# A graph layer with a gated feed-forward: the slots of sorted edges in four parts, three of them summed between the edge chunks

## Chip, cores and metric

The kernel runs on one core of one Trainium2 chip. The metric is the device time of one execution in microseconds, as a median over several runs; lower is better.

## What is computed

A graph with N = 3125 nodes, D = 256 features and E = 53125 edges goes through a message-passing layer and then through a mixture of 8 experts:

```
xn = layernorm(x);  _x = xn @ W_down + b_down                  # N x 64
pair = _x[dst] * edge_attr_64 * edge_weight1                   # E x 64
agg0 = segment_sum(pair, src)                                  # N x 64
agg1, aggh = segment_sum(pair * sph[:, s], src)                # 3 and 5 planes
node = cat(_x*agg0 @ W_up0 + b, sum_s (_x*agg1 @ W_up1)^2, sum_s (_x*aggh @ W_uph)^2)
h = silu(layernorm(node @ W_n1 + b_n1) * g + b) @ W_n2 + b_n2 + xn;  x = x + h
H = gelu(layernorm(x) @ W1 + b1);  e = argmax(softmax(H @ Wg + bg))
out = x + prob[e] * (H @ Wd[e] + bd[e])
```

The edges arrive sorted by `dst`, so `_x[dst]` is nearly sequential; the sum goes by `src`, which is random.

## The kernel before, in words

**Edge stage.** The padded 53248 edges are 416 tiles of 128 (`TILES`), worked in 26 chunks of 16 tiles (`CHUNK`); a chunk has two halves of `STEP` = 8 tiles. The 3125 nodes lie in 200 buckets of W = 16 nodes; a node tile of 128 has 8 of them. Each edge gets a row of 74 floats (64 products, factor, 8 planes, place in the bucket) and is scattered to DRAM (`sorted_edges`) into its bucket's slots: first 128 rows a bucket for chunks 0 to 7, then 256 more for chunks 8 to 25. For chunk c:
- DVE makes 16 one-hots of the bucket pair (L1221) for chunk c + 1, TensorE multiplies them with a triangle of ones (`ranks`, `carry`, L831) into a bank of running counts, DVE picks each edge's rank from it (`places`, L1233 and L1238) and computes the row number (`edge_rows`, L1254 to L1264).
- SP loads a window of 128 rows of the table of `_x` and the edge attributes (L385, L377). TensorE spreads the target numbers (`spread`, L804), ACT turns them into a selection (`picks`, L601 and L605), TensorE gathers with it (`gather`, L853), DVE multiplies with the attributes into one of two record buffers (L1268). DVE and ACT write the other fields (L1249, L618), after the scatters of chunk c - 2 have landed.
- POOL scatters the 16 tiles with 16 indirect DMAs (L502), after waits for the rows of the chunk.

**Fused stage.** When all scatters have landed, SP loads the slots of a bucket pair (two DMAs, L436 and L437, ring of eight). DVE compares the place with 0..15 (L1350) and multiplies with the nine factors (L1354: 128 x 6 x 144), TensorE sums each pair with six matmuls of 144 columns (`sums`, L908), ACT copies two pairs to `agg` (L675). `stages` interleaves this, four pairs a node tile, with the node work, each step of it some tiles behind: `pairx` (L1369), `up` (L931), `squares`, `norms`, `n1` (L940), layer norm with POOL's roots (L523, L525), `silu`, `turn_h`, `n2`, `turn_x`, `lift` and `gate` (L967, L992), `gelu` (L708). Silu and Gelu need different tables of ACT, so both are loaded for each tile.

**Expert stage.** The tokens are sorted by expert through DRAM (`sorted_tokens`, zero-filled by L732) and go through W1 and the expert's Wd (L967, L1062). The change leaves it as it is.

Each engine has its own program, written out by hand in order; semaphores tie them together. In the edge stage most chunks are bodies of hardware loops. A float32 matmul shows as two records. What is around the edge stage's end is short:

```
act.dma_start(msrt..., zeros_m...).then_inc(s["zfill_m"], 16)     # L732, 8.5 MB
dve.tensor_tensor(res[:, :, :], res[:, :, :], bn2[:, :]..., ALU.add)   # L1338
```

Of the kernel before, what the change touches and what calls it, by code (L numbers as in the profile page):

```python
# [23 lines left out]
NB = NT * (L // W)  # L24
# [16 lines left out]
FIRST = 8  # L41
CAP1, CAP2 = L, 2 * L
ROWS1 = NB * CAP1
ROWS = ROWS1 + NB * CAP2
PIECE = NB * CAP2 // FIRST
# [6 lines left out]
RING = 8  # L52
RSQRT = float(0x5f3759df)
ZCOLS = 10 * REC
WORK = 10632
# [14 lines left out]
def gnn_moe(nc, x, src, dst, dst_row, dst_at, sph_b, sph_a, rbf, fac, w_down, b_down, w_up0, b_up0, w_up1, w_uph,  # L70
            w_n1, b_n1, ln_g, ln_b, w_n2, b_n2, w1, b1, wg, bg, wd, bd, out):
    ctx = ExitStack()
    with ctx:
# [14 lines left out]
        arena = sb("arena", [L, 20920])  # L88
        work = sb("work", [L, WORK])

        at = 0

        def early(n):
            nonlocal at
            at += n
            return arena[:, at - n:at]

        onehot = early(2 * CHUNK * NKP // 2).bitcast(BF16).rearrange("p (t k) -> p t k", k=NKP)
        rb = [early(CHUNK * P).rearrange("p (h t c) -> p h t c", h=2, c=P) for _ in range(2)]  # L100

        dsts = early(SUB).bitcast(I32)[0:NSUB, :]
# [1570 lines left out]
```

## Time and profile before

| | |
|---|---|
| median of 3 runs | 1240.87 us (1239.06 to 1242.21) |
| the profiled execution | 1241.4 us, span 1239.2 us |
| PE, DVE, POOL, ACT busy | 744.1, 634.0, 502.3, 420.1 us |
| POOL's scatters (L502) | 416, 415.5 us busy, mean 999 ns |
| mean granted TensorE clock | 0.805 |
| DMA | 124.08 MB, mean 100 GB/s |

### The profile page before, as it was taken

The numbers are of one execution on the slowest core, as the hardware profiler recorded it, in microseconds if no ns is written. First come the engines' busy times: TensorE is split into PE (matmuls) and PEld (weight loads), VectorE is DVE, ScalarE is ACT, GpSimd is POOL, SyncE is SP. The second block draws the span as 40 slices with busy tenths as digits, with TensorE's granted clock in tenths as the row PEclk, the third lists the DMA queues.
The fourth block names the chain that finished last, engine by engine and source line by source line (L and its number), as shares of the span: only waits on it lengthen the run. The fifth ranks groups of instructions, "written<-read, shape, count | busy, mean of one in ns | idle before, by whom it ended". The sixth has DMA issues, their size and how long they took to land.

```text
span 1239.2 us, 22847 instructions
## 1 busy us (share of the span) xinstructions
PE 744.1 (60%) x7026; PEld 614.2 (50%) x7027; DVE 634.0 (51%) x1674; ACT 420.1 (34%) x981; POOL 502.3 (41%) x538
## 2 busy tenths in 40 slices
PE   2655733223323232320178999999987029999996
PEld 1444422112212121210156888888876029999895
DVE  6788655436636463533199888888852301111111
ACT  2223321212122222210034666666665014444331
POOL 0177777777777777778301100001010431111111
PEclk9996765656766565665599999999999569999999
DMA  8775722142212121209963333333181231111110
GB/s 324 282 225 175 216 78 69 50 116 82 70 48 70 50 70 48 69 29 208 168 135 79 71 75 73 73 73 68 35 263 44 111 136 51 45 49 54 52 51 18
DMA packets 130190, 124.08 MB, mean 100 GB/s; under 512 B 55071, under 2 KB 102389, under 8 KB 129879
## 3 DMA queue, kind: packets, MB, share of 16 engines
q1 hardware_dynamic: 90967, 76.95, 22.3%
q10 hardware_dynamic: 22464, 20.88, 7.0%
q0 software_dynamic: 16704, 25.54, 6.3%
q8 instruction: 32, 0.52, 0.2%
q14 instruction: 23, 0.19, 0.1%
HBM read 64.34 MB, written 59.61 MB: 100 GB/s over the span
## 4 chain that ended last, share of the span: by engine, by line
PE 42%; POOL 25%; issue 18%; DVE 6%; DMA 4%; ACT 3%; POOLq 1%; ACTq 1%; SPq 0%; DVEq 0%
POOL sorted_edges L502 24%; PE bank L967 16%; PE bank L1062 8%; PE bank L908 7%; PE bank L940 3%; PE bank L931 2%; PE bank L960 2%; PE bank L769 1%; DMA sorted_edges<-work 1%; PE bank L992 1%; ACT work L708 1%; DMA pair_table_parts<-arena 1%; DMA arena<-in_dst_row 1%; DVE arena L1221 1%; POOLq L502 1%
## 5 line engine op out<-in xcount | busy, mean ns | idle before, releaser
L502 POOL DMA_INDIRECT sorted_edges<-work x416 | 415.5, 999 | 183.0 <-issue 181.5
L804 PE MATMUL bank<-arena,identb 52*128 52x512 bf16 x104 | 49.9, 578 | 296.3 <-ACT arena L601 282.4
L967 PE MATMUL bank<-work,w_sb 128*128 128x128 f32 x1728 | 212.4, 279 | 4.9 <-ACT work L741 2.9
L967 PEld LDWEIGHTS bank<-work,w_sb 128*128 128x128 f32 x1728 | 202.7, 193 | 15.8 <-issue 10.9
L708 ACT ACTIVATE work<-bank,b1c 128x128 f32<-128x128 f32 x432 | 119.9, 377 | 122.0 <-PE bank L967 121.8
L804 PEld LDWEIGHTS bank<-arena,identb 52*128 (+1 forms) x104 | 6.6, 105 | 306.9 <-issue 248.3
L523 POOL TENSOR_SCALAR v<-mv 128x2 f32<-128x2 f32 x27 | 10.4, 387 | 309.3 <-DVE mv L1410 262.0
L908 PE MATMUL bank<-work,arena 128*64 128x144 f32 x1200 | 97.4, 300 | 63.9 <-DVE work L1354 59.8
L1354 DVE TENSOR_TENSOR work<-arena 128x864 f32<-128x864 f32 x100 | 105.8, 1058 | 27.5 <-PE bank L908 21.2
L618 ACT ACTIVATE work<-work 128x16 f32 (+1 forms) x52 | 8.8, 223 | 317.2 <-DMA sorted_edges<-work 309.6
L908 PEld LDWEIGHTS bank<-work,arena 128*64 128x64 f32 x1200 | 71.6, 139 | 83.1 <-issue 82.6
L542 POOL DMA_INDIRECT out_x<-work,oix x29 | 28.5, 984 | 197.6 <-DVE work L1613 183.0
L1062 PE MATMUL bank<-arena,work 128*128 x464 | 104.8, 379 | 0.0
L1611 DVE TENSOR_TENSOR work<-bank,arena 128x256 f32<-128x256 f32 x29 | 12.3, 425 | 170.4 <-PE bank L1062 170.4
L1221 DVE TENSOR_SCALAR arena<-keys,arena 128x101 bf16<-128x101 bf16 x416 | 97.7, 337 | 0.0
L1062 PEld LDWEIGHTS bank<-arena,work 128*128 128x128 f32 x464 | 86.1, 190 | 10.5
L1249 DVE TENSOR_TENSOR work<-work 128x48 f32 (+3 forms) x52 | 10.1, 228 | 156.3 <-DMA sorted_edges<-work 156.3
L853 PEld LDWEIGHTS bank<-arena 128*128 128x128 bf16 x1248 | 61.3, 123 | 31.8 <-issue 30.6
L853 PE MATMUL bank<-arena 128*128 128x64 bf16 x1248 | 67.6, 230 | 1.0 <-DMA arena<-pair_table_parts 1.0
L601 ACT ACTIVATE arena<-bank,from_p 128x1024 bf16<-128x1024 f32 x52 | 57.8, 1112 | 27.5 <-PE bank L804 14.4
L675 ACT ACTIVATE arena<-bank 128x288 f32 (+1 forms) x50 | 21.9, 438 | 110.6 <-PE bank L908 110.6
L1233 DVE TENSOR_TENSOR work<-bank,arena 128x808 f32<-128x808 f32 x52 | 51.7, 995 | 14.3 <-PE bank L831 12.0
(187 smaller groups left out, 1176.2 us busy)
## 6 DMA issues: line engine op xcount, KB each, us to landing
sorted_edges<-arena SPq DMA_DIRECT2D x8, 1850.0 KB
arena<-sorted_edges SPq DMA_DIRECT2D x100, 148.0 KB, 2.4
arena<-in_edge_attr SPq DMA_DIRECT2D x26, 512.0 KB, 4.0
sorted_tokens<-zeros_m ACTq DMA_DIRECT2D x1, 8481.0 KB, 53.0
arena<-in_L_ffn_Wd SPq DMA_DIRECT2D x8, 1024.0 KB, 12.7
work<-sorted_tokens SPq DMA_DIRECT2D x29, 257.0 KB, 2.6
sorted_edges<-arena ACTq DMA_DIRECT2D x1, 7400.0 KB, 30.9
arena<-sorted_edges SPq DMA_DIRECT2D x100, 74.0 KB, 2.0
```

Source lines behind the costliest of these rows:

```text
L502: gp.indirect_dma_start(out=srt[:, :], out_offset=bass.IndirectOffsetOnAxis(ap=posi[par][:, c:c + 1], axis=0), in_=rec[par][:, c, :], in_o ...
L601: act.activation(away[n % 2], halves[:, :, :].rearrange("p b e -> p (b e)"), ACT.Abs, bias=from_p[:, :]).then_inc(s["abs_v"], 1)
L708: done = act.activation(out_[:, lo + m, :], ps[bank][:, m * L:(m + 1) * L], ACT.Gelu, bias=b1c[:, lo + m:lo + m + 1])
L804: done = nc.tensor.matmul(ps[1 + k][:, :], identb[:, bass.ds(h, 1)].broadcast_to([NSUB, L]), reld[:, k * 512:(k + 1) * 512], start=True, s ...
L853: done = nc.tensor.matmul(ps[5 + n % 2][:, t * P:(t + 1) * P], pick[n][:, t, :], xwin[n][:, j, :], start=(j == 0), stop=(j == 2))
L908: done = nc.tensor.matmul(ps[0][h * P:(h + 1) * P, o * BW:(o + 1) * BW], ring[j][:, h, c, 0:P], ohs[o][:, h * SLOTS + c, :, :].rearrange(" ...
L940: done = nc.tensor.matmul(ps[3][:, 0:D], node[par][:, k, :], wn1[:, k, :], start=(k == 0), stop=(k == 2))
L967: done = nc.tensor.matmul(out_[:, m * L:(m + 1) * L], w1_sb[:, k, (lo + m) * L:(lo + m + 1) * L], a[:, k, :], start=(k == 0), stop=(k == 1))
L1062: done = nc.tensor.matmul(ps[6 + par][:, 0:D], hh2[par][:, m, :], wd_sb[:, bass.ds(ex * (HID // L * D) + m * D, D)], start=(m == 0), stop= ...
L1221: done = dve.tensor_scalar(onehot[:, par * CHUNK + t, 0:NK], keys[:, :], pairf[:, bass.ds(c0 + t, 1)], val[:, bass.ds(c0 + t, 1)], ALU.is_ ...
L1233: dve.tensor_tensor(prod[:, cols, 0:NK], ps[0][:, 0:NK].unsqueeze(1).broadcast_to([L, STEP, NK]), own_, ALU.mult).then_inc(s["rank_read"], 1)
L1354: dve.tensor_tensor(ohs[o], oh6[o].unsqueeze(2).broadcast_to([L, 2 * SLOTS, PLANES, W]), slots[:, :, R_FAC:R_FAC + PLANES].unsqueeze(3).br ...
```

## The change

- **Four parts of slots.** Chunks 0-3, 4-9, 10-17 and 18-25 each scatter into a part of their own, with 80, 112, 128 and 128 rows a bucket; the counts start anew at each part. The rows of a node tile's eight buckets are interleaved (row = rank x 8 + bucket), so a partition of a load gets 8 rows in one piece of 2368 bytes.
- **Sums between chunks.** The sums of parts 0, 1 and 2 (75 `slot_sums`, one a part and node tile) are made after the rows of chunks 12 to 25: six a chunk for 12 to 17, seven for 18 and 19, four for 20 to 24, five for 25. SP loads them into a ring of three, which lies in the buffer of W1; DVE makes the products for eight buckets in one go (`slot_hot`), TensorE sums (`slot_sums`, eight matmuls), ACT copies parts 0 and 1 to `agg` (`copy_sums`), DVE adds part 2 (`slot_add`). The fused stage has one part left: one load, one product, eight matmuls a tile, and two adds on DVE (`add_last`) in the place of ACT's copies.
- **Rank one-hots on ACT.** For chunks 13 to 25 ACT makes them, as |v k - v b| and then relu(v - that), 32 activations a chunk.
- **Edge fields in one row.** Attributes, weight and both sets of planes come as rows of 73 floats; the overflow test is made once at the end.
- W1 is loaded after the last slot sum, the bias add L1338 is cut in 25 adds in chunks 6 to 11, the zero fill of `sorted_tokens` follows the W1 load, and all loops of the edge and the fused stage are written out.

The core of the diff:

```diff
-FIRST = 8
-CAP1, CAP2 = L, 2 * L
+PART_CHUNKS = (4, 6, 8, 8)
+CAPS = (80, 112, L, L)
+LATE = 12
+SUMS = [(p, t) for t in range(NT) for p in (0, 1)] + [(2, t) for t in range(NT)]
+DUE_AT = dict(zip(range(LATE, CHUNKS + 1), (0, 6, 12, 18, 24, 30, 36, 43, 50, 54, 58, 62, 66, 70, 75)))
+SL_RING = 3
-RING = 8
+RING = 3
...
+            def load_slots(n):
+                part, t = SUMS[n]
+                if n >= SL_RING:
+                    sp.wait_ge(s["sl_ps"], n - SL_RING + 1)
+                slots_landed(sp, max(part, 1))
+                row = ROW_AT[part] + t * TB * CAPS[part]
+                sp.dma_start(sl_ring[n % SL_RING][0:CAPS[part], :, :]..., srt[row:row + TB * CAPS[part], :]...)
...
+            def one_hots(c):
+                act.wait_ge(s["rank_done"], 2 * c - 1)
+                for t in range(CHUNK):
+                    col, k = c * CHUNK + t, (c - LATE - 1) * CHUNK + t
+                    if k >= 2:
+                        act.wait_ge(s["oh_v"], k - 1)
+                    act.activation(awayk[:, t % 2, 0:NK], nkeys[:, :], ACT.Abs, bias=pairf[...], scale=val[...])
+                    act.wait_ge(s["awayk_v"], k + 1)
+                    done = act.activation(onehot[...], awayk[:, t % 2, 0:NK], ACT.Relu, bias=val[...], scale=-1.0)
...
+            for c in range(LATE, CHUNKS):
+                fields(c)
+                if c + 1 < CHUNKS:
+                    picks(2 * c + 2)
+                    one_hots(c + 1)
+                    picks(2 * c + 3)
+                for n in due(c):
+                    copy_sums(n)
+            act.wait_ge(s["sl_ps"], len(SUMS))
+            act.dma_start(w1_sb[:, :, :], w1...).then_inc(s["ld_w1"], 16)
...
+            def slot_hot(n):
+                one, nine = hot_of(sl_ohs[n % 2], sl_oh6[n % 2], sl_ring[n % SL_RING], CAPS[SUMS[n][0]])
+                dve.wait_ge(ld_sl[n % SL_RING], 16 * (n // SL_RING) + 16)
+                dve.tensor_tensor(*one).then_inc(s["sl_oh"], 1)
+                dve.wait_ge(s["sl_oh"], n + 1)
+                if n >= 2:
+                    dve.wait_ge(s["sl_ps"], n - 1)
+                dve.tensor_tensor(*nine).then_inc(s["sl_ohs"], 1)
...
+            for c in range(LATE, CHUNKS):
+                places(c)
+                rows_of(c)
+                for n in due(c):
+                    slot_hot(n)
+                    if n:
+                        slot_add(n - 1)
...
-                stages(next_hot, (((1, pairx, 0),), (), ((3, norm_in, 5),), ((3, norm_out, 2), (2, norms, 0))), dve.Fori)
+                stages((((1, pairx, 0),), ((-1, hot, 0),), ((0, add_last(0), 0), (3, norm_in, 5)),
+                        ((3, norm_out, 2), (0, add_last(1), 0), (2, norms, 0))))
```

In what order things stand is seen best in the programs themselves. TensorE, a late chunk of the edge stage before (`ranks`, `spread`, `gather`, `carry`, twice):

```order
L831 MATMUL bank<-arena,lowb 128x101 x8
L804 MATMUL bank<-arena,identb 128x512 x2
L853 MATMUL bank<-arena 128x64 x24
L831 MATMUL bank<-arena,uppb 128x101 x8
L831 MATMUL bank<-arena,lowb 128x101 x8
```

TensorE now, chunk 12 after its first `ranks` (L848 with uppb is `carry`, with lowb `ranks`, L821 `spread`, L871 `gather`, L891 the slot sums, 6 x 8):

```order
L848 MATMUL bank<-arena,uppb 128x101 x8
L848 MATMUL bank<-arena,lowb 128x101 x8
L848 MATMUL bank<-arena,uppb 128x101 x8
L821 MATMUL bank<-arena,identb 128x512 x2
L871 MATMUL bank<-arena 128x64 x48
L821 MATMUL bank<-arena,identb 128x512 x2
L848 MATMUL bank<-arena,lowb 128x101 x8
L891 MATMUL bank<-recs,w_sb 64x144 x48
```

The first `ranks` of the next chunk, which needs the next chunk's one-hots, stands in front of this chunk's slot sums, and the next `carry` behind them. `spread` stands behind the second `carry`.

DVE before, the last chunk but one, from `places` to the products:

```order
L1233 TENSOR_TENSOR work<-bank,arena 128x8x101
L1238 TENSOR_REDUCE work<-work 128x8
L1249 TENSOR_TENSOR work<-work 128x16x3
L1249 TENSOR_TENSOR work<-work 128x16x5
L1254 TENSOR_TENSOR work<-work,arena 128x16
...
L1268 TENSOR_TENSOR work<-bank,arena 128x8x64 x2
```

DVE now, a chunk with sums of part 2 (L1286 and L1291 are `places`, L1311 and L1315 the fields and products, L1331 and L1335 `slot_hot`, L1345 `slot_add`):

```order
L1286 TENSOR_TENSOR work<-bank,arena 128x8x101
L1291 TENSOR_REDUCE work<-work 128x8
L1300 TENSOR_TENSOR work<-work,arena 128x16
...
L1311 TENSOR_TENSOR work<-arena 128x16x8
L1315 TENSOR_TENSOR work<-bank,arena 128x8x64 x2
L1331 TENSOR_TENSOR recs<-w_sb,iota_w 128x128
L1335 TENSOR_TENSOR recs<-recs,w_sb 128x8x144
L1345 TENSOR_TENSOR arena<-arena,bank 128x288 x2
```

The products of the slots stand behind the chunk's own rows and in front of the next chunk's `places`; an add of part 2 stands behind each product.

## Rows read from the trace of the kernel before

**Rows 1.** The page's part 4, chain that ended last: the line by engine and line.
```profile
POOL sorted_edges L502 24%; PE bank L967 16%; PE bank L1062 8%; PE bank L908 7%; PE bank L940 3%; PE bank L931 2%; PE bank L960 2%; PE bank L769 1%; DMA sorted_edges<-work 1%; PE bank L992 1%; ACT work L708 1%; DMA pair_table_parts<-arena 1
```

**Rows 2.** Timeline, POOL: start us, us, line, op, tiles [idle before].
```profile
304.70 0.98 POOL L502 DMA_INDIRECT sorted_edges<-work  x1 [0.31 <-issue]
...
450.60 0.98 POOL L502 DMA_INDIRECT sorted_edges<-work  x1 [0.30 <-issue]
...
600.43 0.98 POOL L502 DMA_INDIRECT sorted_edges<-work  x1 [0.30 <-issue]
```

**Rows 3.** Timeline, all engines, one chunk of the edge stage.
```profile
451.69 0.34 ACT L618 ACTIVATE work<-work 128x16 f32 x2 [15.59 <-DMA sorted_edges<-work]
...
451.95 1.11 ACT L601 ACTIVATE arena<-bank,from_p 128x1024 bf16<-128x1024 f32 x1
...
453.09 1.06 ACT L605 ACTIVATE arena<-arena 128x1024 bf16<-128x1024 bf16 x1
...
455.42 0.87 PE L831 MATMUL bank<-arena,uppb 128*128 128x101 bf16 x8
...
456.90 1.03 PE L804 MATMUL bank<-arena,identb 52*128 52x512 bf16 x2
...
459.21 0.54 PE L831 MATMUL bank<-arena,lowb 128*128 128x101 bf16 x8
...
460.56 1.00 DVE L1233 TENSOR_TENSOR work<-bank,arena 128x808 f32<-128x808 f32 x1
```

**Rows 4.** Timeline, DVE and POOL at DVE's long sum.
```profile
561.51 6.86 DVE L1338 TENSOR_TENSOR recs<-recs,bn 128x6400 f32<-128x6400 f32 x1
561.51 0.98 POOL L502 DMA_INDIRECT sorted_edges<-work  x1 [0.30 <-issue]
...
562.80 6.42 POOL L502 DMA_INDIRECT sorted_edges<-work  x1 [0.31 <-issue]
```

**Rows 5.** Timeline, DVE and POOL at a shorter sum.
```profile
116.97 0.69 DVE L1204 TENSOR_TENSOR arena<-arena 128x512 f32<-128x512 f32 x1
...
117.21 1.31 POOL L502 DMA_INDIRECT sorted_edges<-work  x1 [0.92 <-issue]
```

**Rows 6.** Groups by line, 692 to 894 us: xcount, busy us, mean ns, idle before.
```profile
L1354 DVE TENSOR_TENSOR work<-arena 128x864 f32<-128x864 f32 x65 | 68.8, 1058 | 22.0 <-PE bank L908 16.7
...
L908 PE MATMUL bank<-work,arena 128*64 128x144 f32 x770 | 61.5, 295 | 0.0
...
L1350 DVE TENSOR_TENSOR arena<-arena,iota_w 128x96 f32<-128x96 f32 x64 | 16.1, 251 | 0.0
L675 ACT ACTIVATE arena<-bank 128x288 f32 (+1 forms) x32 | 14.3, 448 | 26.2 <-PE bank L908 26.2
...
L1388 DVE TENSOR_TENSOR work<-bank,bn 128x256 f32<-128x256 f32 x16 | 6.8, 425 | 6.1 <-PE bank L940 6.1
...
L704 ACT ACTIVATE g<-bank 128x128 f32<-128x128 f32 x16 | 4.4, 277 | 14.5 <-PE bank L992 14.5
```

**Rows 7.** Timeline, PE, a step of the fused stage without sums.
```profile
912.71 2.05 PE L967 MATMUL bank<-work,w_sb 128*128 128x128 f32 x16
...
921.25 1.53 PE L940 MATMUL bank<-wn,work 128*128 128x256 f32 x6 [1.04 <-ACT work L683]
...
923.29 2.05 PE L967 MATMUL bank<-work,w_sb 128*128 128x128 f32 x16
```

**Rows 8.** Timeline, ACT's queue, SP's queue and PE between the stages.
```profile
556.39 0.62 ACTq L732 DMA_DIRECT2D sorted_tokens<-zeros_m  x1
...
609.72 0.40 SPq L436 DMA_DIRECT2D arena<-sorted_edges  x1
...
614.43 3.15 PE L908 MATMUL bank<-work,arena 128*64 128x144 f32 x24 [52.15 <-DVE work L1354]
```

**Rows 9.** The page's part 6, a load of the fused stage: xcount, KB, us.
```profile
arena<-sorted_edges SPq DMA_DIRECT2D x100, 148.0 KB, 2.4
```

**Rows 10.** Windows, 300 to 550 us: busy of each engine, PE clock, DMA.
```profile
300.00:550.00 250.00, 78.07 (x1038) 55.82 (x1038) 120.84 (x356) 55.70 (x72) 188.54 (x193) 0.61 0.19 56
```

More of the change, by code:

```diff
@@ L87, in gnn_moe @@
         res = recs[:, :, D:2 * D]
-        arena = sb("arena", [L, 20920])
+        arena = sb("arena", [L, ARENA])
         work = sb("work", [L, WORK])
[L92 to L102, printed above, removed]
@@ L217, in gnn_moe @@
+        lg = take_work(NT * NE).rearrange("p (t e) -> p t e", e=NE)
+        yo = [take_work(D) for _ in range(2)]
+        assert where_at <= at_zeros
+        none = sb("none", [1, NK])
+        identb = sb("identb", [NSUB, NSUB], BF16)
+        from_p, first = sb("from_p", [L, 1]), sb("first", [L, 1])
+        nkeys = sb("nkeys", [L, NK], BF16)
         xT = sb("xT", [L, PAIRS, W])
@@ new lines, in _, with load_last, fused @@
+            slots_landed(sp, PARTS - 1)
+            def load_last(t):
+                if t >= RING:
+                    sp.wait_ge(s["agg_ps"], 4 * (t - RING + 1))
+                row = ROW_AT[PARTS - 1] + t * TB * L
+                sp.dma_start(ring[t % RING].rearrange("p b r -> p (b r)"),
+                             srt[row:row + TB * L, :].rearrange("(p b) r -> p (b r)", b=TB)).then_inc(ld_ring[t % RING], 16)
+            def fused():
+                for t in range(NT):
+                    load_last(t)
@@ L451, in general @@
                         spill_rows(h, t)
-            choose(sp, lambda: buckets(sp, load_bucket), general)
+            choose(sp, fused, general)
             sp.wait_ge(s["nx_ready"], NT)
@@ L882, in _ @@
             spread(2 * AHEAD + 1)
-            with pe.Fori(AHEAD // 2, FIRST // 2) as i:
-                for par in range(2):
-                    chunk(i, par)
-            nc.tensor.matmul(rank, onesf[0:1, :], none[:, :], start=True, stop=True)
-            with pe.Fori(FIRST // 2, CHUNKS // 2 - 1) as i:
-                for par in range(2):
-                    chunk(i, par)
-            chunk(CHUNKS // 2 - 1, 0)
-            chunk(CHUNKS // 2 - 1, 1, last=True)
-            pe.wait_ge(s["pt_sb"], XBATCH)
@@ L1271, in add_x, with slot_add @@
+            def slot_add(n):
+                part, t = SUMS[n]
+                if part == 2:
+                    dve.wait_ge(s["sl_ps"], n + 1)
+                    dve.wait_ge(s["sl_cp"], t + 1)
+                    for k in range(2):
+                        row = agg[:, 4 * t + 2 * k:4 * t + 2 * k + 2, :, :].rearrange("p q s w -> p (q s w)")
+                        dve.tensor_tensor(row, row, ps[3 + k][:, 0:2 * BW], ALU.add).then_inc(s["sl_add"], 1)
             def add_x(t):
-                row = res[:, bass.ds(t, 1), :].rearrange("p a d -> p (a d)")
```

803 lines of the change are left out of this document (420 added, 383 removed).

## The prediction

> **What bounds the kernel now.** I read the chain that ended last first: POOL's scatter holds 24% of the span and four TensorE lines most of the rest [rows 1]. So there are stages with different owners. The timeline of POOL shows the edge stage: chunk 12's first scatter starts at 304.70, chunk 19's at 450.60, the last of all at 600.43, each 0.98 us long with 0.30 of issue in front [rows 2]. That is 1.29 us each, 20.6 us for the 16 of a chunk. One chunk on the other engines [rows 3] shows that they wait for it: ACT stood idle 15.59 us until a scatter had landed, 1.1 us after POOL began the next chunk at 450.60 [rows 2, 3]. So the rows of a chunk are ready about 17 us before POOL wants them. In the fused stage the groups by line [rows 6] show TensorE without idle time (L908: 0.0 of waiting) over 202 us, in which L1388 ran 16 times: 12.63 us for a node tile, and TensorE is the owner. What is moved here goes from the fused stage, where it costs TensorE time, to chunks 12 to 25, where all engines but POOL have gaps.
>
> **Edge stage, POOL itself.** POOL still issues 416 scatters at 1.29 us. DVE's new products (L1335: 128 x 1152, both inputs in SBUF) cost it something. The trace has the pattern: while the 6.86 us sum of L1338 ran, a scatter took 6.42 instead of 0.98 us [rows 4], and beside the 0.69 us L1204 one took 1.31 [rows 5]. In both it ended as if it had got its first access, some 0.12 us after its start, only when DVE ended: 568.37 + 0.86 = 569.2, and 117.66 + 0.86 = 118.5. A product of 1152 elements takes 1.36 us, from 1.058 for 864 [rows 6]; it begins to block some 0.15 us after its start, since the scatter that started together with L1338 was not held [rows 4]. A hold of 1.2 us on a scatter of 1.29 costs 0.56 us if it falls at random, 0.46 in a row of products at 1.75 us each. I take 0.45, for 75 products 34 us; ends 0 and 75 x 1.2 = 90. L1338's own 5.4 us go, since its work is cut into 25 short adds. The Trainium skill, SBUF — State Buffer, section Who interferes with whom, says that a `tensor_tensor` takes only the read half of the shared ports and that descriptor generation needs the write half, so that it does not stall such DMAs (it marks this as inferred). By that rule the term is 0 and not 34, the forecast, which the loop below sets, stays as it is, and rival A ends where B does; the 6.42 us row speaks against it.
>
> **Edge stage, the loop through the other engines.** From chunk 12 on, one chunk hands over to the next through one serial loop (order rows above): DVE's second rank product, TensorE's `carry`, `spread`, ACT's `picks`, ACT's 16 one-hots of the next chunk, TensorE's `ranks`, the slot sums queued behind them, `carry` and `ranks` again, DVE's product. Its terms for a chunk with six sums:
> - carry 0.54 and spread, 1.03 at half clock, so 0.6 at full: 1.2 with hand-overs [rows 3];
> - picks: 1.11 + 1.06 and a 0.03 gap: 2.2 [rows 3];
> - one-hots: ACT has no 101-column row; 16 columns pass in 0.34 for two, 128 in 0.277 [rows 3, 6]. I take 0.27. A pair is 0.27, the dependent gap of 0.03 and 0.27 less the 0.1 that a next start overlaps: 0.47, times 16, 7.5 to 7.7 (ends 16 x 0.34 = 5.4 and 16 x 0.6 = 9.6);
> - ranks after ACT's long turn, at half clock: 0.87 [rows 3]. Up to here 12.0.
> - six sums. A sum is 16 matmul records: 2.1 us at half clock (3.15 for 24 after an idle stretch [rows 8]), 1.3 at full (61.5 / 770 x 16 [rows 6]). Counted from the end of ranks: sums 1 and 2, already fed, end at 2.1 and 4.2. ACT's copy of the pair (0.45 x 2, overlapped) ends at 5.0, sum 3 at 6.3. The ring has three buffers, a load takes 2.6 us (2.4 for 148 KB [rows 9], these are 189 to 303 KB): load 4 is issued at 2.1, load 5 at 4.2, load 6 at 6.3, which lands at 8.95. The compare (0.3, from 0.251 for 96 elements) and the product 6 end at 10.65, sum 6 at 12.0. Carry and ranks 1.1, DVE's product 1.0 [rows 3]: 14.2.
>
> That is 26.5 us with 0.3 of hand-overs; 28.3 with seven sums. With four sums of the third part each sum waits for DVE's add to `agg` (2 x 0.47, from 0.425 for 256 [rows 6]): 12.1 after ranks, 24.4 in all. POOL needs 20.6 plus 1.8 to 3.2 of port waits. So the loop is the slower one, and the 17 us of lead are used up. Chunk 12's rows are ready at 286 (304.7 less 1 for an earlier start, less 17.8), chunk 13's 28 later (the loop, and 1.5 more since ACT begins it only with a landing), chunk 25's after five loops of 26.5, two of 28.3 and five of 24.4 (311 us): 625. POOL adds 22: last scatter ends at 647, before 601.4. **Edge stage +46.** With full clock everywhere and ACT at its lower end it is +25 or less, and then POOL's own path sets it: 303.7 + 288.4 + 34 + 3 = 629, **+28**.
>
> The earlier start: part 0's zero fill shrinks from 128 to 80 rows a bucket and three loads of edge fields go; the first scatter waits for DVE and the table anyway. I take 1 us, ends 0 and 6. One `edge_rows` load of 584 KB for 512 costs nothing, a chunk's 20 us cover it. The clears are in more pieces and lie earlier than their waits. The unrolled loops cost nothing that the trace shows. The 10 adds of a chunk in 6 to 11 (about 0.45 us each) fall into DVE's idle half.
>
> **Between the stages.** Now the 8.5 MB zero fill is issued at 556.39 and runs 53 us, the last scatter lands with it, and the first load goes at 609.72, 8.3 us after POOL's end [rows 8]. It moves behind the last slot sum and the W1 load, to about 3 us before POOL's end: less backlog in front of the last scatter (3 to 4 us), but the first tile loads run beside the fill. I take -3, ends -6 and +5.
>
> **Fused stage.** TensorE's sums fall from 48 records a tile to 16: 32 x 0.08 = 2.56 us, so TensorE alone would need 10.1. But a step of this pipeline without any sums, at its end, lasted 10.58 us (912.71 to 923.29), with TensorE waiting 1.04 for ACT's squares [rows 7]: a loop n1, turn_h, ACT's copy, Gelu, Silu with its table loads, Gelu, squares. The sums that remain fill its gaps; 10.7 a tile. DVE drops four products and compares (4 x 1.26) and gains 1.7 + 2 x 0.47: about 8, plus a wait for POOL's roots that no product covers any more, still under 10.7. 16 steady tiles save 1.93 each, 31; the nine of the ramp about 2 each (DVE issued four products ahead of each tile), 17. **-48**, ends -30 (11.4 a tile) and -60 (10.1).
>
> **Sum.** +46 - 3 - 48 = -5. The profiled execution took 1241.4 us (span 1239.2), the median of the runs is 1240.87, half a microsecond less. **Forecast 1236 us.** A measurement here tells 0.3%, 3.7 us, from no change.
>
> **Rivals.**
> A: the loop is shorter than POOL's path, and the port waits alone lengthen the edge stage. For it: ACT's one-hots may stream better than 0.47, full clock once TensorE is busier. Against: six sums behind a serial ACT turn. 1241.4 + 28 - 3 - 48 = 1218.
> B: neither loop nor ports hold POOL; scatters stay at 1.29 us throughout. The edge stage gains 1 + 5.4: 1241.4 - 6 - 3 - 48 = 1184. Against it stands the 6.42 us scatter. This is the end to which the skill's rule on the shared ports (SBUF — State Buffer) would lead.
> C, slower: TensorE stays at half clock through the slot sums, since each burst follows a pause of 6 to 8 us (the granted clock of this stage has a mean of 0.61 now [rows 10], and the burst at 614.43 ran its first 24 records at half rate [rows 8]). Then a sum is 2.1 throughout: 30 us a chunk with six, 32.5 with seven, 27 with four: the stage grows by 85, the whole by 34: 1275. It decides early: a loop only 0.4 us longer than my 26.5 cancels the gain of 5, 0.7 us makes it slower.
> D: the change doesn't do its work, because a bucket's part overflows and the general path runs. 200 buckets get 41, 61, 82 rows on average in parts of 80, 112 and 128: under 1 in 100, and milliseconds if so.
>
> **How the numbers follow.** Forecast case 46 in 100, its own range 1222 to 1252; A 20, B 4, C with all loops well above mine 30. Faster: A, B and 22 of my case, 0.46. Within 0.3%: 0.14. Slower: C and 10 of my case, 0.40. The range leaves out B and the ends of A and C: 1210 to 1272.
>
> **What would show it.** After chunk 12 POOL's idle time in front of a chunk's first scatter grows to 3 to 6 us with DVE as releaser (loop), or single scatters last 1.2 to 2.2 us (ports). ACT's 32 one-hot activations of a chunk take 7.5 us. Chunk 25's last scatter ends near 647. The fused tiles come every 10.7 us with short TensorE waits for ACT. I am wrong if POOL's chunks stay at 20.6, if they exceed 28, or if fused tiles take over 11.5.

## The result and the profile after

The changed kernel takes 1357.04 us in the median of four executions (1354.83 to 1358.52). Beside the kernel before that is a ratio of 1.092, 95% interval 1.090 to 1.095: **slower by 9%**, where 1236 us and a range of 1210 to 1272 were forecast. The profiled execution has a span of 1353.0 us, 113.8 more than before. Three moments divide it:

| | before | after | difference | forecast |
|---|---|---|---|---|
| last scatter ends | 601.4 | 739.7 | +138.3 | +46 |
| from there to the first compare of the fused stage | 11.6 | 21.1 | +9.5 | -3 |
| from that compare to the end | 626.2 | 592.3 | -34.0 | -48 |

The loss lies in the edge stage. POOL's timeline, at the first chunk that is late and at one in the middle (start us, us, line, op, idle before):

```profile
325.60 0.98 POOL L501 DMA_INDIRECT sorted_edges<-work  x1 [0.30 <-DVE work L1315]
...
357.83 1.86 POOL L501 DMA_INDIRECT sorted_edges<-work  x1 [4.65 <-DVE work L1315]
...
459.90 1.87 POOL L501 DMA_INDIRECT sorted_edges<-work  x1 [11.51 <-DVE work L1315]
...
478.42 1.58 POOL L501 DMA_INDIRECT sorted_edges<-work  x1 [0.30 <-issue]
...
482.14 0.98 POOL L501 DMA_INDIRECT sorted_edges<-work  x1 [0.31 <-issue]
493.42 1.81 POOL L501 DMA_INDIRECT sorted_edges<-work  x1 [10.30 <-DVE work L1315]
```

Before, nearly every scatter had 0.30 us in front of it and took 0.98 [rows 2]. Now POOL stands idle in front of a chunk's first scatter from chunk 14 on, 4.65 us at first, 11.51 and 10.30 at chunks 17 and 18, 14.7 at the most, until DVE's product (L1315) has the rows; and single scatters take 1.2 to 2.1 us. The same as groups by line over chunks 12 to 25, the last figures being the idle time and what ended it:

```profile
L501 POOL DMA_INDIRECT sorted_edges<-work x227 | 265.0, 1168 | 171.9 <-DVE work L1315 104.3 <-issue 67.6
```

104 us of waiting for DVE, and a mean of 1168 ns. What held DVE back stands in TensorE's groups by line, 330 to 700 us:

```profile
L891 PE MATMUL bank<-recs,w_sb 80*64 80x144 f32 (+2 forms) x976 | 119.9, 427 | 29.3 <-ACT arena L633 14.4 <-DVE arena L1345 12.5 <-DVE recs L1335 2.4
...
L848 PE MATMUL bank<-arena,lowb 128*128 128x101 bf16 x184 | 19.0, 277 | 136.3 <-ACTq L625 136.3
```

`ranks` (L848 with lowb) waited 136 us for ACT's queue, in 11 loops, 12.4 each: by far the longest of TensorE's waits, beside 29 in front of the sums. (In a twelfth loop of this window the wait, 11.9 us, is booked on another matmul, L856.) One loop whole, from ACT's timeline:

```profile
457.27 1.06 ACT L596 ACTIVATE arena<-arena 128x1024 bf16<-128x1024 bf16 x1
458.24 0.46 ACT L619 ACTIVATE arena<-nkeys,arena 128x101 bf16<-128x101 bf16 x1
458.73 0.38 ACT L622 ACTIVATE arena<-arena 128x101 bf16<-128x101 bf16 x1
...
459.01 0.46 ACT L619 ACTIVATE arena<-nkeys,arena 128x101 bf16<-128x101 bf16 x1
...
470.37 0.38 ACT L622 ACTIVATE arena<-arena 128x101 bf16<-128x101 bf16 x1
470.92 1.11 ACT L592 ACTIVATE arena<-bank,from_p 128x1024 bf16<-128x1024 f32 x1 [0.17 <-ACT arena L622]
472.07 1.06 ACT L596 ACTIVATE arena<-arena 128x1024 bf16<-128x1024 bf16 x1
476.47 0.71 ACT L633 ACTIVATE arena<-bank 128x288 f32<-128x288 f32 x2 [3.34 <-PE bank L891]
...
486.66 0.71 ACT L633 ACTIVATE arena<-bank 128x288 f32<-128x288 f32 x2 [4.42 <-PE bank L891]
...
490.31 1.11 ACT L592 ACTIVATE arena<-bank,from_p 128x1024 bf16<-128x1024 f32 x1 [2.72 <-PE bank L821]
...
492.42 0.46 ACT L619 ACTIVATE arena<-nkeys,arena 128x101 bf16<-128x101 bf16 x1
```

and TensorE's:

```profile
471.52 0.86 PE L848 MATMUL bank<-arena,lowb 128*128 128x101 bf16 x8
472.31 4.11 PE L891 MATMUL bank<-recs,w_sb 80*64 80x144 f32 x32
477.32 4.17 PE L891 MATMUL bank<-recs,w_sb 80*64 80x144 f32 x32 [0.90 <-ACT arena L633]
482.38 4.24 PE L891 MATMUL bank<-recs,w_sb 80*64 80x144 f32 x32 [0.89 <-ACT arena L633]
486.55 0.86 PE L848 MATMUL bank<-arena,uppb 128*128 128x101 bf16 x8
487.21 0.88 PE L848 MATMUL bank<-arena,lowb 128*128 128x101 bf16 x8
489.19 0.55 PE L848 MATMUL bank<-arena,uppb 128*128 128x101 bf16 x8 [1.09 <-DVE work L1286]
489.67 0.60 PE L821 MATMUL bank<-arena,identb 52*128 52x512 bf16 x2
```

A pair of one-hots comes every 0.77 us (458.24, 459.01), the 16 take from 458.24 to 470.75, and only then `ranks` runs. The six sums stand behind it from 472.31 to 486.62: 2.1 us each, with 0.90 in front of the second and of the third pair of them, where ACT copies. `carry`, `ranks`, `carry` and `spread` follow to 490.3, ACT's picks to 492.4, and the next one-hots begin at 492.42, **34.2 us** after those of the chunk before. Of the 75 sums 64 took over 2 us and eight under 1.3: TensorE had half clock in nearly all of them.

The place between the stages, in the chain that ended last (start us, us, what):

```profile
738.68 11.12 DMA sorted_edges<-work
...
750.66 10.08 DMA arena<-sorted_edges
```

The last scatter took 11.12 us to land, where 8.10 had stood before, and the first slot load 10.08, where such a load took 2.4 [rows 9]. And a fused step, by DVE's product with `xT` (L1463):

```profile
933.34 0.74 DVE L1463 TENSOR_TENSOR arena<-arena,xT 128x576 f32<-128x576 f32 x1
...
944.30 0.76 DVE L1463 TENSOR_TENSOR arena<-arena,xT 128x576 f32<-128x576 f32 x1
```

10.96 us a tile, where it was 12.63 [rows 6]. TensorE is still the owner: its groups over 851 to 1026 us show no wait above 2.5 us.

```profile
L1012 PE MATMUL bank<-work,w_sb 128*128 128x128 f32 x515 | 66.2, 282 | 0.0
...
L954 PE MATMUL bank<-arena 128*64 128x144 f32 x248 | 28.9, 312 | 0.0
...
L985 PE MATMUL bank<-wn,work 128*128 128x256 f32 x96 | 24.5, 392 | 2.5 <-ACT arena L700 0.6
```

### The profile page after: what moved, and what is told of

Read it like the earlier page. It is cut to its first block, busy times and chain, and to the rows that moved or that the text cites. A ratio compares the mean times of both kernels' runs of the same rounds, so it can differ in the third digit from the quotient of the medians.

```text
span 1353.0 us, 21915 instructions
## 1 busy us (share of the span) xinstructions
PE 850.4 (63%) x7430; PEld 697.2 (52%) x7431; DVE 659.9 (49%) x1524; ACT 574.8 (42%) x1397; POOL 538.6 (40%) x538
## 4 chain that ended last, share of the span: by engine, by line
PE 48%; ACT 17%; issue 12%; DVE 10%; POOL 8%; DMA 5%; POOLq 0%; SPq 0%; ACTq 0%; DVEq 0%
PE bank L1012 14%; PE bank L891 9%; POOL sorted_edges L501 7%; PE bank L1109 7%; ACT arena L622 6%; ACT arena L619 6%; PE bank L848 3%; PE bank L985 3%; PE bank L976 2%; PE bank L954 2%; DVE work L1286 2%; DMA arena<-sorted_edges 2%; PE bank L1005 2%; DMA sorted_edges<-work 1%; ACT arena L592 1%
## 5 line engine op out<-in xcount | busy, mean ns | idle before, releaser
L891 PE MATMUL bank<-recs,w_sb 112*64 112x144 f32 (+2 forms) x1200 | 150.1, 431 | 42.6 <-DVE arena L1345 23.2
L725 ACT ACTIVATE arena<-bank,b1c 128x128 f32<-128x128 f32 x432 | 119.9, 377 | 123.5 <-PE bank L1012 123.2
L891 PEld LDWEIGHTS bank<-recs,w_sb 112*64 112x64 f32 (+2 forms) x1200 | 126.1, 213 | 62.6 <-issue 61.9
L1335 DVE TENSOR_TENSOR recs<-recs,w_sb 80x1152 f32<-80x1152 f32 (+1 forms) x75 | 101.8, 1358 | 81.1 <-PE bank L891 79.0
L848 PE MATMUL bank<-arena,lowb 128*128 128x101 bf16 x416 | 42.5, 274 | 152.0 <-ACTq L625 148.8
L848 PEld LDWEIGHTS bank<-arena,lowb 128*128 128x128 bf16 x416 | 33.8, 135 | 162.4 <-ACTq L625 155.2
L821 PE MATMUL bank<-arena,identb 52*128 52x512 bf16 x104 | 41.1, 485 | 111.2 <-ACT arena L592 97.4
L1109 PE MATMUL bank<-arena 128*128 x464 | 104.8, 380 | 0.0
L619 ACT ACTIVATE arena<-nkeys,arena 128x101 bf16<-128x101 bf16 x208 | 95.3, 458 | 0.0
L1109 PEld LDWEIGHTS bank<-arena 128*128 128x128 f32 x464 | 86.2, 191 | 10.4
L622 ACT ACTIVATE arena<-arena 128x101 bf16<-128x101 bf16 x208 | 79.4, 382 | 6.8
L954 PE MATMUL bank<-arena 128*64 128x144 f32 x400 | 50.2, 339 | 36.9 <-DVE arena L1449 24.1
L848 PE MATMUL bank<-arena,uppb 128*128 128x101 bf16 x416 | 40.5, 266 | 50.6 <-DVE work L1286 50.6
L1286 DVE TENSOR_TENSOR work<-bank,arena 128x808 f32<-128x808 f32 x52 | 51.7, 993 | 35.0 <-PE bank L848 34.9
L821 PEld LDWEIGHTS bank<-arena,identb 52*128 52x128 bf16 x104 | 6.2, 100 | 120.3 <-ACT arena L592 103.6
## 6 DMA issues: line engine op xcount, KB each, us to landing
arena<-in_L_ffn_Wd SPq DMA_DIRECT2D x8, 1024.0 KB, 12.5
```

The costliest lines, as they stand in the source:

```text
L619: act.activation(awayk[:, t % 2, 0:NK], nkeys[:, :], ACT.Abs, bias=pairf[:, col:col + 1], scale=val[:, col:col + 1]).then_inc(s["awayk_v"], 1)
L622: done = act.activation(onehot[:, c % 2 * CHUNK + t, 0:NK], awayk[:, t % 2, 0:NK], ACT.Relu, bias=val[:, col:col + 1], scale=-1.0).then_in ...
L725: done = act.activation(out_[:, lo + m, :], ps[bank][:, m * L:(m + 1) * L], ACT.Gelu, bias=b1c[:, lo + m:lo + m + 1])
L848: done = nc.tensor.matmul(rank, m[:, :], onehot[:, par * CHUNK + k * STEP + t, 0:NK], start=False, stop=True, skip_group_check=True)
L891: done = nc.tensor.matmul(ps[3 + q // 2][h * P:(h + 1) * P, q % 2 * BW:(q % 2 + 1) * BW], sl_ring[n % SL_RING][0:CAPS[part], b, 0:P], sl_o ...
L954: done = nc.tensor.matmul(ps[0][h * P:(h + 1) * P, q % 2 * BW:(q % 2 + 1) * BW], ring[t % RING][:, b, 0:P], ohs[par][:, b, :, :].rearrange ...
```

## The experiments

Theory L says that the serial loop through ACT and TensorE sets the pace and each of its terms counts in full. Theory P says that DVE's products hold POOL, M that the slot loads crowd the DMA engines, F that the zero fill holds up what stands between the stages. Each ratio is against runs of the kernel before on the same chip. The chips differ: the kernel before took 1239.3 us on one and 1249.5 on another, so runs from different chips are better compared by their ratios than by their times.

**e1: the one-hots back on DVE.**

```diff
-                par, ahead = c % 2, c < LATE
+                par, ahead = c % 2, c + 1 < CHUNKS
...
                     picks(2 * c + 2)
-                    one_hots(c + 1)
                     picks(2 * c + 3)
...
```

> One part of the change is undone: DVE makes the rank one-hots of chunks 13 to 25, as it does for the earlier ones, beside its rank products. The trace of the change shows from chunk 14 on one chunk every 28 to 38 us, and for chunk 17 to 18 a loop of 34.1 us: ACT's one-hots 12.5, ranks 1.5, six slot sums 14.3, carry, ranks, carry and spread 3.7, picks 2.1. Theory L (the loop sets the pace, and each of its terms counts in full): without the one-hots the loop is 21.6, POOL's own path (20.3 plus 2 to 3 us of held scatters) takes over at 23 to 24 us a chunk, the last scatter ends at 645 to 660 instead of 739.7, the whole at 1262 (1250 to 1285). Theory P (DVE's products hold POOL, and the waits follow from that): DVE has 4 us more a chunk, nothing gets shorter, 1350 to 1365. Theory M (the slot loads crowd the DMA engines, so rows and scatters come late): unchanged, 1350 to 1360.

1250.76 us, ratio 1.0073 (1.0054 to 1.0093), last scatter at 638.3. POOL's groups by line for chunks 12 to 25:

```profile
L501 POOL DMA_INDIRECT sorted_edges<-work x227 | 262.4, 1156 | 73.0 <-issue 72.1 <-DVE work L1314 0.3 <-DVE work L1305 0.3
```

The wait for DVE is gone, the idle time is the 0.30 us of issue alone, and 106 us of the 116 lost are back. What stays in the edge stage is the mean of 1156 ns. L holds, M falls (the slot loads are all there), and P is no more than the remaining 37 us of the edge stage. The last scatter ended 7 us earlier than the 645 to 660 expected.

**e2: hardly any product.**

```diff
-                dve.tensor_tensor(*nine).then_inc(s["sl_ohs"], 1)
+                dve.tensor_tensor(*[v[:, 0:1] if k < 3 else v for k, v in enumerate(nine)]).then_inc(s["sl_ohs"], 1)
```

> Leaves work out: of each slot product of the edge stage only one of the eight buckets is made (144 elements instead of 1152), so the sums of the first three parts run over old contents; all else stays. Theory L: the six sums are TensorE's 2.1 us each and ACT's copy of 0.9 between pairs, DVE's product is not among the waits, so the loop stays at 33 to 34 us, while POOL's long scatters (1.2 to 1.9 us, some 3 us a chunk) return to 0.98: the last scatter ends at 735 to 740, the whole takes 1345 to 1357. Theory P: POOL goes back to 20.6 us a chunk, last scatter near 601, the whole near 1220. Theory M: as theory L.

1323.68 us, last scatter at 716.8: seven of the eight buckets of each product are left out, so the sums are of old contents; the scatters are back at 0.99 us on average and the kernel is still 6.6% slower than before, so P is not the cause. But my figure missed by 21 us. The last scatter came 23 us earlier than in the change, and the sum phases were shorter: 12.1 us in the first five loops against 13.8 to 15.3. One of the later loops in TensorE's timeline:

```profile
455.82 0.75 PE L856 MATMUL bank<-none,onesf 1*128 1x101 f32 x2 [12.62 <-ACTq L625]
...
457.29 4.11 PE L891 MATMUL bank<-recs,w_sb 80*64 80x144 f32 x32
462.30 4.11 PE L891 MATMUL bank<-recs,w_sb 80*64 80x144 f32 x32 [0.90 <-ACT arena L633]
467.30 4.11 PE L891 MATMUL bank<-recs,w_sb 80*64 80x144 f32 x32 [0.89 <-ACT arena L633]
```

This loop has half clock and its sums take what they took in the change. Of all sums 19 instead of 8 took the time of full clock here (under 1.3 us), among them three of the four in each of chunks 22 to 24, where four sums took 8.8 us instead of 10.8 to 11.8. The rows of chunk 25 were ready 19 us earlier than in the change (695.4 against 714.8), and 15 us of that are shorter sum phases, most of it by the clock: in the change TensorE waited only 3.2 us in all for slot products. Why the clock was better here was not found out.

**e3: all sums behind chunk 25.** `DUE_AT` is `(0,) * 14 + (75,)`.

> All 75 slot sums stand behind chunk 25 instead of 4 to 7 behind each chunk; the same work, and ACT still makes the late one-hots. Theory L: without sums the loop is 34.1 less 14.3, 19.8 us, below POOL's 20.6, so the last scatter ends at 597 to 605. The 75 sums then stand alone: 2.1 to 2.7 us each at half clock with copies, adds and loads, 160 to 200 us from about 585, and the fused stage begins behind them: the whole 1340 to 1400. Theory P: the same end of the scatters, since the products are gone from POOL's time too. If ACT's turn were enough to be late by itself, the chunks would come every 22 us or more and the last scatter after 620.

1387.71 us, ratio 1.117. The last scatter ended at 605.9, a us beyond the 597 to 605 expected, and POOL never waited between chunks: with ACT's one-hots alone the loop is hidden, but only just. It came to 21.2 us, not to the 19.9 that 34.2 less 14.3 gives, and the lead of the rows over POOL shrank from 17.1 us at chunk 12 to 12.5 at chunk 25. It takes both parts of the change together to be late. The sums then stood alone:

```profile
620.00:700.00 80.00, 64.39 (x496) 55.83 (x496) 51.72 (x67) 10.68 (x30) 0.00 (x0) 0.50 0.33 93
700.00:790.00 90.00, 50.89 (x370) 41.07 (x370) 57.88 (x107) 0.00 (x0) 0.00 (x0) 0.50 0.41 108
```

The granted clock (the third figure from the end) was 0.50 in both windows, and a sum of the third part came every 3.19 us with 2.19 of TensorE and 1.00 of waiting for DVE's add. Three of the 75 sums took 1.20 us, the last of them at 618; from 622 to 773 us, where TensorE did nothing but sums, the clock stayed at half.

**e4: the same work in another order.**

```diff
                     spread(2 * c + 3)
-                    ranks(c + 1, 0)
                 for n in due(c):
                     slot_sums(n)
+                if c + 1 < CHUNKS:
+                    ranks(c + 1, 0)
...
+                copies = [n for n in due(c - 1) if SUMS[n][0] == 1]
                 for t in range(CHUNK):
+                    if t in (5, 10, 15) and copies:
+                        copy_sums(copies.pop(0))
...
```

> The same work in another order: TensorE makes the slot sums of a chunk ahead of the next chunk's ranks, while ACT makes the one-hots, and ACT's copies of the sums stand between its one-hots (after the 5th, 10th and 15th) instead of behind them. Theory L: the sums (14.3) run beside ACT's turn (12.5 plus three copies of 0.75), so the loop is 15 + 2.1 + 1.5 + 3.7 = 22 us, about POOL's own 23 to 24: the last scatter ends at 645 to 665, the whole takes 1265 (1250 to 1290). Theory P: the products still hold POOL, 1345 to 1360. Theory M: the same loads in less time, no better than now, 1350 to 1370.

1273.13 us, ratio 1.0249 (1.0205 to 1.0294), last scatter at 657.5. Not an instruction less, and 84 us are back: the price was the order. Both times lie in the expected ranges, but the loop came to 27 us with six sums, not 22; POOL waits before chunks 17 to 20, some 4 us each. Most of the 5 us is ACT's turn, which took 18.8 us and not 15, because the copies that now stand between its one-hots wait for their sums, 4.4 us in this loop (ACT's timeline):

```profile
407.01 0.71 ACT L636 ACTIVATE arena<-bank 128x288 f32<-128x288 f32 x2 [2.76 <-PE bank L894]
...
412.88 0.71 ACT L636 ACTIVATE arena<-bank 128x288 f32<-128x288 f32 x2 [1.27 <-PE bank L894]
```

Another part is that DVE's rank product comes later behind the slot products (TensorE waits for it some 2.2 us a loop instead of 1.1).

**e5: the small one-hot in PSUM.**

```diff
-                one, nine = hot_of(sl_ohs[n % 2], sl_oh6[n % 2], sl_ring[n % SL_RING], CAPS[SUMS[n][0]])
+                one, nine = hot_of(sl_ohs[n % 2], ps[7][:, n % 2 * TB * W:(n % 2 + 1) * TB * W]..., sl_ring[n % SL_RING], ...)
```

> The changed kernel with one difference: the small one-hot of a slot (128 columns, L1331) is written to a free PSUM bank, so that the product (L1335) reads one input from PSUM and one from SBUF. In the traces of the change and of e1 scatters whose access fell inside a product took 1.55 to 1.63 us on average (66 and 71 of them), those inside products or adds with one PSUM input 0.98 (37 and 66 of them). Theory P (two SBUF inputs hold POOL): scatters at 0.98 throughout, the chunks' own 23.3 us go to 20.5; the loop stays 33 us with six sums since it waits for ACT and TensorE, so the last scatter ends at 715 to 735 (e2, with hardly any product at all: 716.8) and the whole takes 1325 to 1350. If what held the scatters is the product's work and not its ports, they stay at 1.6 and the whole at 1357.

1349.55 us, 7 us less than the change, at the upper end of what was expected; the last scatter ends at 737.1, 2 us beyond it. The same operation in the change, with its two inputs in SBUF, and here, with one in PSUM (timelines of POOL and DVE):

```profile
474.62 1.35 DVE L1335 TENSOR_TENSOR recs<-recs,w_sb 80x1152 f32<-80x1152 f32 x1 [10.08 <-PE bank L891]
475.05 1.78 POOL L501 DMA_INDIRECT sorted_edges<-work  x1 [0.30 <-issue]
```

```profile
476.02 1.35 DVE L1335 TENSOR_TENSOR recs<-bank,w_sb 80x1152 f32<-80x1152 f32 x1 [9.99 <-PE bank L891]
476.73 0.98 POOL L501 DMA_INDIRECT sorted_edges<-work  x1 [0.31 <-issue]
```

The scatter that starts 0.4 us after the product is held to 1.78 us in the one and takes 0.98 in the other. Over the stage the mean of those that fell inside a product goes from 1626 to 1063 ns. So the inputs are what holds POOL. The six scatters that were still held over 1.5 us bear it out:

```profile
359.23 1.87 POOL L501 DMA_INDIRECT sorted_edges<-work  x1 [12.05 <-DVE work L1315]
359.96 0.29 DVE L1331 TENSOR_TENSOR bank<-w_sb,iota_w 112x128 f32<-112x128 f32 x1
```

Each started inside a product that the compare of the next slots (L1331, both inputs still in SBUF) followed with no gap, and each ended 0.85 us after the end of that compare. Other scatters in the same place took 0.98; what parts the two was not found out. In a product that was followed by an operation with an input in PSUM none was held.

And it is worth 7 us only, of which 2.6 lie in the edge stage, since the time that POOL gains is waited for the loop. The wait for DVE grew from 104 to 139 us.

**e6: e1 and e5 together.**

> e1 and e5 together: DVE makes the late one-hots, and the slot one-hot lies in PSUM. In e1 POOL never waits between chunks (0.30 us everywhere after chunk 12), so its 37 us over the kernel before are all held scatters (L1334: 71 scatters, 40.7 us over 0.98). Without them the last scatter ends at 600 to 608, and the whole takes 1250.8 less 34: 1213 to 1220. If another wait stands close behind the held scatters (DVE has some 21 us of work in a chunk of 20.6), chunks come every 21 to 22.5 us, the last scatter ends at 612 to 630, and the whole takes 1225 to 1243.

1230.28 us, ratio **0.989** (0.987 to 0.991): 1.1% less than the kernel before. The last scatter ended at 618.1, the second of the two cases expected:

```profile
L501 POOL DMA_INDIRECT sorted_edges<-work x226 | 227.4, 1006 | 86.8 <-issue 69.2 <-DVE work L1314 16.1 <-ACT work L609 0.9
...
464.29 0.98 POOL L501 DMA_INDIRECT sorted_edges<-work  x1 [5.53 <-DVE work L1314]
...
491.10 0.98 POOL L501 DMA_INDIRECT sorted_edges<-work  x1 [6.52 <-DVE work L1314]
```

The mean is down to 1006 ns, and the second limit shows: before chunks 19 and 20, behind chunks 18 and 19 with seven sums each, POOL waits 5.53 and 6.52 us. Their loops are 26.8 us, those with six 22.7 to 24.2.

**e7: the zero fill earlier,** in ACT's program at chunk 23, on top of e6.

> e6 with the 8.5 MB zero fill of sorted_tokens issued by ACT at chunk 23 instead of behind the last slot sum. In the change the fill is issued at 737.49, 2.2 us before the last scatter ends, and the first slot load of the fused stage lands at 760.76, 21 us after that scatter, where the kernel before took 11.6. Theory F (the fill takes the DMA engines from the first loads): the stretch falls to 10 to 12 us and the ramp's tiles come with less delay: 8 to 13 us less than e6. If the fill delays the last chunks' loads and scatters by as much, 0 to 3 less.

1236.39 us, ratio 0.9944 (0.9922 to 0.9965), 6 us more than e6: neither of the two cases expected. The first compare came 7.9 us after the last scatter (15.6 in e6), but the fill fell on the loads of the last chunks:

```profile
589.20 0.98 POOL L501 DMA_INDIRECT sorted_edges<-work  x1 [10.87 <-DVE work L1315]
...
605.25 0.30 DVE L1331 TENSOR_TENSOR bank<-w_sb,iota_w 128x128 f32<-128x128 f32 x1 [8.12 <-DMA w_sb<-sorted_edges]
```

POOL waited 10.87 and 6.80 us before chunks 24 and 25, and a slot load held DVE for 8.12.

**e8: the kernel before with L1338 in 25 pieces.**

```diff
-            dve.tensor_tensor(res[:, :, :], res[:, :, :], bn2[:, :].unsqueeze(1).broadcast_to([L, NT, D]), ALU.add)
+            for t_ in range(NT):
+                dve.tensor_tensor(res[:, t_, :], res[:, t_, :], bn2[:, :], ALU.add)
```

> The kernel before with its single 6.86 us sum (L1338) cut into 25 of 0.42 us, nothing else. The one scatter of 6.42 us goes, and the last scatter ends at 596 to 598 instead of 601.4. But the fill issued at 556.39 ends at about 609, and the first slot load of the fused stage was issued at 609.72: if that load waits for the fill, the gain ends there and the time is that of before within 0.2% (1241 to 1244). If it hung on the last scatter alone, 1236 to 1238.

1244.38 us, ratio 1.0001 (0.9987 to 1.0015): no change. The last scatter ended at 595.5, 5.9 us earlier (596 to 598 was expected), and the first compare came at 613.08, where it was 612.97. The gain ends in front of that load, as expected if it waits for the fill.

**e9: the changed kernel with the fill in the fused stage,** ahead of ACT's squares of tile 8.

```diff
+            def squares_fill(t, par):
+                if t == 8:
+                    fill_tokens()
+                squares(t, par)
...
```

> The changed kernel with the 8.5 MB zero fill of sorted_tokens issued in the fused stage, ahead of ACT's squares of tile 8, where the DMA share was 0.11 in the trace of the change; it is needed only behind the stage. Theory F (the fill, issued 2.2 us before the last scatter ended, holds back the first slot loads): from the last scatter (739.7 in the change) to the first compare (760.76) 8 to 12 us instead of 21, the tile loads of the ramp no longer 9.9 us each, and the end 12 to 17 us earlier: 1340 to 1345. If the 21 us hang on the landing of the last scatters and the branch, nothing changes: 1355 to 1358.

1336.90 us, ratio 1.0787 (1.0748 to 1.0826), 20 us less than the change, or 17 by the two ratios. The chain at the same place:

```profile
737.82 2.23 DMA sorted_edges<-work
```

The last scatter lands in 2.23 us instead of 11.12, and the first compare comes 6.1 us behind it, where 8 to 12 were expected. F holds: this fill cost 15 us between the stages and 2 in the ramp; another 1.6 lie behind the fused stage, and for them no cause is shown.

**e10: e6 with the fill there.**

> e6 with the same place of the fill. In e6 the last scatter ended at 618.1 and the first compare of the fused stage stood at 633.8 after waiting for its load, and tiles of the ramp came late too. e7 had shown 7.9 us from scatter to compare, but paid 18 us in the last chunks' loads. Theory F: both are avoided, 1230.3 less 8 to 14: 1216 to 1222. Otherwise 1228 to 1232.

1213.73 us, ratio **0.979** (0.976 to 0.982), the lowest median of all. It lies 2 us under the range expected, on a chip where the kernel before was 5 us faster than on that of e6. The last scatter ends at 615.6, the compare comes at 622.2.

**e11: e10 with the sums spread more evenly,** `DUE_AT` (0, 6, 12, 18, 24, 30, 36, 42, 47, 52, 57, 62, 66, 70, 75).

> e10 with the 75 sums spread more evenly: no chunk has seven (before: two of them), two more go behind chunks 20 to 23 (five each instead of four). In e6 POOL waited before chunks 18 to 20, 1.7, 5.5 and 6.5 us, the last two behind the chunks with seven sums, and 0.7 to 1.3 before chunks 21, 23, 24 behind four sums of the third part. Theory L: a seventh sum costs its 2.2 to 3 us in the loop, so 4 to 6 us go there; five sums with parts of both kinds cost 2 us each over the four where the loop is at POOL's 20.6, so up to 6 come back: 1213 to 1222, within 4 us of e10. If the spread decided the waits alone, 10 to 14 less than e10.

1215.54 us, ratio 0.9792 (0.9754 to 0.9829), the same as e10. The waits of 4.5 and 7.6 us before chunks 19 and 20 went down to 2.4 and 0.3, and 2.4 to 4.9 us came before chunks 18, 21, 22 and 23. Within the 0.3% that can be told apart here, what the sums cost is their number and not their spread.

**e12: half of the late one-hots on DVE.**

```diff
+                    elif k and c + 1 < CHUNKS:
+                        one_hots(c + 1, k).then_inc(s["oh_d"], 1)
...
-                for t in range(CHUNK):
-                    col, k = c * CHUNK + t, (c - LATE - 1) * CHUNK + t
+                for t in range(STEP):
+                    col, k = c * CHUNK + t, (c - LATE - 1) * STEP + t
...
```

> The changed kernel with the late one-hots shared: ACT makes those of a chunk's first eight tiles, DVE those of the other eight. It asks whether ACT's turn counts one for one in the loop. Theory L: a pair of activations costs 0.78 us in the trace of the change, so the loop of 34.1 us loses 8 x 0.78 = 6.2 us and becomes 27.9; the loops of 28 to 31 us come down to POOL's own 23 to 24. Twelve loops, 65 to 75 us: the last scatter ends at 665 to 675 and the whole takes 1285 (1275 to 1298). If ACT's turn is late only behind another wait, such as the ranks or the copies of the sums, so that taking half of it off buys little, it stays above 1320; e1, without ACT's one-hots, took 1250.8.

1287.56 us, ratio 1.0315 (1.025 to 1.0379), last scatter at 666.7: both inside what L gave. ACT's turn went from 12.5 to 6.3 us, and the loop with six sums from 34.2 to 27.3; it counts at least one for one:

```profile
L849 PE MATMUL bank<-arena,lowb 128*128 128x101 bf16 x184 | 19.9, 285 | 60.2 <-ACTq L626 60.2
```

`ranks` waits 60 us in place of 136.

## Why the prediction was wrong

**The loop as owner was right, its length was not.** The prediction named the loop, its members and their order, and measured it stands just so. It put 26.5 us on a loop with six sums; it is 34.2. The rows of chunk 25 were to be ready at 625 from 286; they were at 714.8 from 288.1. That is 87.7 us over 13 loops, 6.75 each, and nearly the whole miss of the edge stage (92). The lead of 17 us that I gave the rows was 14.7 in the kernel before (chunk 19's rows were ready at 435.9, POOL came at 450.60), but in the change chunk 12's rows were only 2 us later than I had put them. Two terms carry the miss:

- **ACT's one-hots: the step that failed.** I took 0.47 us a pair, with ends of 0.34 and 0.60, from a row of 16 columns and one of 128 [rows 3, 6]. The pair takes 0.77: the first activation 0.46, the second 0.38 [ACT's timeline above], with its start 0.49 behind the first. 12.4 us a chunk instead of 7.6, 4.8 more in each of 13 loops: 62 us. It lay outside my own ends. Neither row had what these have: a scale and a bias that are both read from memory, per partition. A nearer row stood on the page of the kernel before, Gelu's activation with a bias from memory:

```profile
L708 ACT ACTIVATE work<-bank,b1c 128x128 f32<-128x128 f32 x432 | 119.9, 377 | 122.0 <-PE bank L967 121.8
```

It takes 0.377 us where the copy of as many columns takes 0.277 [rows 6]. Put into my sum, it gives an estimate of 0.38 + 0.03 + 0.38 - 0.1 = 0.69 us a pair, 11.0 a chunk, beyond my upper end of 9.6. Whether the operands or the function make the difference no run shows. e12 shows that ACT's turn counts in full in the loop, and e1 that nearly all of the lost time comes back without it.
- **The slot sums: the term of rival C.** I let the clock rise after two sums. It stayed at half in 64 of 75, so six took 14.2 us and not 12.0, four 11.7 at the end and not 10.0. That is some 25 us over the stage. Rival C had 30 us a loop for this reason; with the one-hots' 4.8 it would have been right to a us. C alone (1275) was not enough, the two errors had to come together.

**The port waits: right, and worth little here.** The products hold POOL as said: 66 scatters beside them lost 42 us in the change and some 75 lost 41 in e1, for a term of 34 with ends 0 and 90. In the change the loop hides nearly all of it (e5: 7 us). In e1 no loop hides it, and e6 had 20 us back; a second limit, the loop with seven sums, keeps most of the rest. Rival A's last scatter, at 629, was at 638.3 in e1. The Trainium skill, SBUF — State Buffer, section Who interferes with whom, says of a DVE instruction with two SBUF inputs that it contends with a GpSimd instruction that reads SBUF, and of one with at most one, outside the 2-port modes, that it does not: by that rule e5 and e6 come out as they did. The note in that section which I weighed, that `tensor_tensor` does not stall descriptor generation, marked as inferred, does not hold for this scatter: 1.78 against 0.98 us. Rival B, which rested on it, fell.

**L1338's 5.4 us** go, as e8 shows (5.9), but in the kernel before they were worth nothing.

**Between the stages: wrong sign.** I gave -3 with ends of -6 and +5, and it was +9.5. I had seen that the first loads would run beside the fill, and gave it no price of its own. The fill, issued 2.2 us before the last scatter, made that scatter land in 11 us and the first load in 10. e9, without it, is 17 to 20 us shorter.

**The fused stage: right in kind, 14 us too much.** A tile takes 10.96 us against 10.7 forecast, and the 16 steady ones save 27 against 31. But it is TensorE that sets it and not the loop through ACT: it waits hardly at all. The ramp was to save 17 and saved 7 at most: its tiles had come every 9 to 12 us before too, since they lacked part of the node work, so there was no 12.63 to shorten, and the fill took 2.

**Both signs were in the forecast.** I had written that a loop 0.7 us longer than mine makes the change slower, and then gave 0.40 to that side and ended the range at 1272. Against a margin of 0.7 us stood two terms, each extrapolated, whose own ends added up to more than 5 us a loop; the range should have carried 13 loops of these ends.

## What to carry to other kernels

Before work is moved to an idle engine, ask whether that engine's turn stands in the loop that hands one step to the next: here 12 us of ACT and 14 us of TensorE were put behind one another by a single instruction order. The first alone never made POOL wait (e3), the second, with its products kept off POOL's reads, put the last scatter back by 17 us (e6), both together by 138, and e4 had 84 us back without removing any work. A term that is multiplied by the number of loops deserves its widest ends, above all where no row shows the operation with the same operands, and all rows of that engine should be read before one is chosen. And a bulk fill costs nothing only where nobody waits for a transfer: the same 8.5 MB cost 17 to 20 us in one place, held the last chunks back by 18 in another, and showed nothing in a third.

## What was not expected of the hardware

- An activation of 101 columns in bf16 with scale and bias both from memory (Abs) takes 0.46 us, one with the bias alone (Relu) 0.38; 128 columns as a plain copy take 0.277 [rows 6].
- TensorE kept half clock through 151 us of nothing but slot sums, those of the third part each 2.19 us with 1.00 of waiting behind it (e3).
- A scatter is held by a DVE product with both inputs in SBUF and not by the same product with one in PSUM: 1626 against 1063 ns for those that fell inside one (change and e5). The six that were still held in e5 ended 0.85 us after the two-SBUF-input compare that followed the product.
- With an 8.5 MB fill under way the last scatter took 11.1 us to land, without it 2.2 (change and e9).
